# Third and fourth layer: the next weights' high parts copied by VectorE behind the last maxima, and GpSimd's last low part behind the last output group

## The chip, the cores and the metric

The kernel runs on all eight cores of one Trainium2 chip. Each core computes half of the queries of one batch element; the cores don't exchange anything. The metric is the device time of the slowest core in microseconds. Each core has TensorE (PE), VectorE (DVE), ScalarE (ACT), GpSimd (POOL) and SyncE (SP), each of which works through its own program in order and waits on semaphores for the others.

## What is computed

Four cross-attention layers, one behind the other. The first ends in an MLP, and so does the fourth. The change is in the code that the third and the fourth layer share. Cut to that, the reference is:

```python
# third layer: keys from a normalised context of 512 tokens, 16 heads of 16
Q = (hidden_states @ Wq.T).reshape(B, Tt, HEADS, HEAD_DIM).transpose(0, 2, 1, 3)
...
scores = jnp.einsum('bhtd,bhsd->bhts', Q, K) * scale
...
attn = jax.nn.softmax(scores, axis=-1)
out = jnp.einsum('bhts,bhsd->bhtd', attn, V)
out = out.transpose(0, 2, 1, 3).reshape(B, Tt, D)
out = out @ Wo.T
return hidden_states + jnp.tanh(gate) * out
# fourth layer: keys from the context and the stream (512 + 256 tokens), then an MLP of width 1024
attn_out = attn_out @ out_w + out_b + residual
out = rmsnorm(attn_out, postnorm_w)
out = jax.nn.gelu(out @ mlp_w1 + mlp_b1) @ mlp_w2 + mlp_b2
return out + residual
```

Products are in float32 precision, made of three products of a high and a low part each. So every weight matrix is split before it is used: a high part (the weight rounded to the type fp32r) and a low part (weight minus high part).

## The kernel before

`key_masked_attention` (L1774) is called twice, for the third layer (tiles named `l2...`, 256 queries, 512 keys) and for the fourth (`l3...`, 128 queries, 768 keys). Each call is one block of five hand-ordered engine programs. The 16 heads are worked in NG = 4 groups of four heads. A group has STEPS steps: four in the third layer, three in the fourth. The loop over G runs past the number of groups, so that stages of several groups lie in one round:

- Group G: TensorE makes scores (L1975), VectorE takes the negated maxima over the keys (L2184 to L2192).
- Group G-1: the maxima are turned (L1989), ScalarE copies them (`shift_copies`, L2113 and L2117), GpSimd subtracts for their low part (L1881), and SyncE moves both parts by DMA into rows of `q_stack` (L1859).
- Group G-2: TensorE makes the scores again, turned and shifted by the maxima (`scores_turned`, L2003, two banks per step out of a ring of three), ScalarE takes their exponential (L2107) and TensorE multiplies with the values (`av`, L2013).
- Group G-3: VectorE copies the sum out of its bank (`av_sb`, L2229), TensorE turns it back (`back`, L2023), ScalarE copies it (`back_sb`, L2140), VectorE takes the reciprocal of the denominators (L2237, in the program of the next round), GpSimd multiplies (`attn`, L1887).

The first `av` of a group waits for the `av_sb` of the group before it, as both use one bank. A `back_sb` waits for the `attn` of the group before it. Behind the last group TensorE runs five filling products whose result is not used (L41), turns `attn` (L2058), runs four more, and multiplies with the output weights. ScalarE and VectorE split `attn` in between (L2143, L2243).

In these rounds the weights of the next stage are split too, in pieces of 128x512: four pieces in the third layer (for the fourth), eight in the fourth (for the MLP). `SplitWeights.high` (L971 to L977) is ScalarE's copy to the high part, `SplitWeights.low` (L979 to L983) is GpSimd's subtraction, which waits for that piece's high part. Before the change they stand so in the rounds G = 3 to 6:

```python
if s % 3 == 1 and G >= 3:                                  # ScalarE, after an exponential
    next_weights.high(act, (2 * G - 6 + s // 3,) if s // 3 < 2 else ())
...
if G >= 3:                                                 # GpSimd, at the end of a round
    next_weights.low(pool, (2 * G - 6, 2 * G - 5))
```

GpSimd's round holds the shift's low part for group G-1, then `attn` of group G-4, then the two low parts.

Of the kernel before, what the change touches and what calls it, by code (L numbers as in the profile page):

```python
# [259 lines left out]
class FirstMlpInputs:  # L260
# [22 lines left out]
    def low(self, pool, i):  # L283
        pool.wait_ge(self.high_done, i + 1)
        pool.tensor_tensor(self.lo[:, i, :], self.raw[:, i, :], self.hi[:, i, :].bitcast(FP32), ALU.subtract).then_inc(self.low_done, 1)
# [672 lines left out]
class SplitWeights:  # L958
# [12 lines left out]
    def high(self, act, pieces):  # L971
        for i in pieces:
# [3 lines left out]
                act.wait_ge(self.loaded, 16 * len(self.sources))  # L976
            act.activation(self.hi[:, i, :], self.raw[:, i, :], ACT.Copy).then_inc(self.high_done, 1)  # L977

    def low(self, pool, pieces):  # L979
        for i in pieces:  # L980
            if i < self.pieces:
                pool.wait_ge(self.high_done, i + 1)
                pool.tensor_tensor(self.lo[:, i, :], self.raw[:, i, :], self.hi[:, i, :].bitcast(FP32), ALU.subtract).then_inc(self.split, 1)  # L983
# [734 lines left out]
NG = 4  # L1718
# [55 lines left out]
def key_masked_attention(nc, sh, sel, L, k_src, ready, small, dest, next_weights):  # L1774

    SK, KT, KU, SU, STEPS, NS, LQT, LQ = L.SK, L.KT, L.KU, L.SU, L.steps, L.NS, L.QT, L.Q
# [4 lines left out]
    with ExitStack() as ctx:  # L1781
# [89 lines left out]
        @block.gpsimd  # L1871
        def _(pool):
            pool.memset(values[:], 0.0).then_inc(values_blank, 1)
            pool.wait_ge(values_blank, 1)
            pool.memset(values[:, :, :, HD:HD + 1], 1.0).then_inc(values_blank, 1)
            for G in range(NG + 4):
                if 0 <= G - 1 < NG:
                    pool.wait_ge(shift_copied, G)
                    if G > 1:
                        pool.wait_ge(shift_loaded, (G - 1) * 32)  # L1880
                    pool.tensor_tensor(shift[1][:], shift_full[:], shift[0][:].bitcast(FP32), ALU.subtract).then_inc(shift_ready, 1)  # L1881
                if 0 <= G - 4 < NG:
                    done = G - 4
                    pool.wait_ge(inv_ready, done + 1)
                    at = done * 4 * HD
                    for t in range(LQT):
                        last = pool.tensor_tensor(attn[:, t, at:at + 4 * HD].rearrange("p (h d) -> p h d", h=4),  # L1887
                                                  back_sb[:, t, :].rearrange("p (h d) -> p h d", h=4)[:, :, 0:HD],
                                                  inv[:, t, :].rearrange("p (h o) -> p h o", o=1).broadcast_to([P, 4, HD]), ALU.mult)
                    last.then_inc(back_used, 1)  # L1890
                if G >= 3:
                    next_weights.low(pool, (2 * G - 6, 2 * G - 5))

        @block.tensor
        def _(pe):
# [164 lines left out]
            idle_products(pe, sh, sh.one(0), 4)  # L2060
            pe.wait_ge(attn_ready, KD)
            bank_free(pe, ("out", 0))
            at = slice(3 * D, 4 * D)
            for t in range(LQT):
                for k in range(KD):
# [4 lines left out]
        @block.scalar  # L2070
        def _(act):
            def high(x):
                if x[0] in ("v", "score"):
                    return
                if x[0] == "shift":
                    shift_copies(0)
                    return
                bank = job_bank(x)
                act.wait_ge(job_done, L.n_job[x] + 1)
                if x[0] == "x":  # L2080
                    last = act.activation(x_t[0][:], bank.rearrange("p (k q) -> p k q", k=KD), ACT.Copy)
                elif x[0] == "q":
                    for half in range(KD):
                        last = act.activation(q_part[0][:, half, :], bank[:, half * LQ:(half + 1) * LQ], ACT.Identity, bias=cols[:, half:half + 1])
                elif x[0] == "k":
                    _, kk, key, width = x
                    last = act.activation(k_part[0][:, kk, key:key + width], bank[:, 0:width], ACT.Identity, bias=cols[:, 2 + kk:3 + kk])
                elif x[0] == "sk":
                    G, piece = x[1:]
                    if piece == 2:  # L2090
                        last = act.activation(k_stack[G][:, :, 512:SK], bank.rearrange("p (h k) -> p h k", h=2), ACT.Identity, bias=sel.ones_k[:])
                    else:
                        last = act.activation(k_stack[G][:, piece, 0:512], bank, ACT.Identity, bias=sel.ones_k[:])
                else:
                    groups = slice(x[1], x[1] + 1) if LQT > 1 else slice(2 * x[1], 2 * x[1] + 2)
                    last = act.activation(q_stack[:, groups, :, :].rearrange("p g h q -> p (g h q)"), bank, ACT.Identity,
                                          bias=sel.ones_q[:], scale=L.scale)
                last.then_inc(act_done, 1)

            def exp(G, s):  # L2100
                act.wait_ge(st_done, G * NS + s + 1)
                n, half = unit_of(G, s // 2), s % 2
                if n >= 2:
                    act.wait_ge(av_done, (n - 1) * KU)
                heads = slice(2 * half + s // 2 % 2, 2 * half + s // 2 % 2 + 1) if SU == 2 else slice(2 * half, 2 * half + 2)
                to = pt[n % 2][:, heads, :, :].rearrange("p h k q -> p (h k q)")
                act.activation(to, t_bank(("st", G, s)), ACT.Exp).then_inc(exp_done, 1)  # L2107

            def shift_copies(G):
                act.wait_ge(shift_turned, G + 1)  # L2110
                if G:
                    act.wait_ge(shift_loaded, G * 32)
                act.activation(shift[0][:], shift_bank, ACT.Copy).then_inc(shift_high, 1)  # L2113
                if G:
                    act.wait_ge(shift_ready, G)
                act.wait_ge(shift_high, G + 1)
                act.activation(shift_full[:], shift_bank, ACT.Copy).then_inc(shift_copied, 1)  # L2117

            if with_norm:
                act.wait_ge(var_ready, 1)  # L2120
                act.activation(root[:], var[:], ACT.Sqrt).then_inc(root_ready, 1)
            act.wait_ge(sel.columns, 2)
            act.wait_ge(small.loaded, small.total)
            for x in L.jobs:
                high(x)
            if gated:
                act.activation(gate[:], gate[:], ACT.Tanh).then_inc(gate_ready, 1)
            for G in range(2, NG + 3):
                for s in range(NS):
                    if s == 2 and G - 1 < NG:  # L2130
                        shift_copies(G - 1)
                    if G - 2 < NG:
                        exp(G - 2, s)
                    if s % 3 == 1 and G >= 3:
                        next_weights.high(act, (2 * G - 6 + s // 3,) if s // 3 < 2 else ())
                if G - 3 >= 0:
                    act.wait_ge(back_done, G - 2)
                    if G - 3 > 0:
                        act.wait_ge(back_used, G - 3)
                    act.activation(back_sb[:], back_bank.rearrange("p (t q) -> p t q", t=LQT), ACT.Copy).then_inc(back_copied, 1)  # L2140
            for k in range(KD):
                act.wait_ge(turn_done, k + 1)
                act.activation(attn_hi[:, k], t_bank(("turn", k))[:, 0:LQ], ACT.Copy).then_inc(attn_high, 1)  # L2143

        @block.vector
        def _(dve):
# [76 lines left out]
            for G in range(2, NG + 4):  # L2223
                for step in range(STEPS):
                    if 0 <= G - 3 < NG and (G - 2) * STEPS + step == (G - 3) * STEPS + last_product:
                        dve.wait_ge(av_done, (G - 2) * KT)
                        if G - 3 > 0:
                            dve.wait_ge(back_done, G - 3)
                        dve.tensor_copy(av_sb[:], av_bank).then_inc(av_copied, 1)  # L2229
                    if G < NG:  # L2230
                        maxima(G, step)
                    if step == 0 and 0 <= G - 4 < NG:
                        done = G - 4
                        dve.wait_ge(back_copied, done + 1)
                        if done:
                            dve.wait_ge(back_used, done)
                        dve.reciprocal(inv[:], back_sb[:].rearrange("p t (h d) -> p t h d", h=4)[:, :, :, HD]).then_inc(inv_ready, 1)  # L2237

            for t in range(LQT):
                dve.tensor_tensor(dest[:, t, :], sh.xs[:, t, :], rows[:, D:2 * D], ALU.add).then_inc(bias_added, 1)  # L2240
# [128 lines left out]
```

## Time and profile before

| | |
|---|---|
| median of 3 runs | 549.38 us (547.74 to 553.05) |
| the profiled execution | 548.87 us; span of its slowest core (core 0) 547.1 us |
| the other cores' spans | 536.9 to 543.4 us |
| busy in the span | PE 92%, DVE 70%, ACT 58%, POOL 41% |
| third layer, last maximum to the turned outputs (core 0) | 451 to 466 us |
| fourth layer, last maximum to the turned outputs (core 0) | 511 to 525 us |

Times in rows are microseconds from the start of the span. A row of the timeline has the start, the length, engine, line, operation, output and inputs, shape and number of instructions, and in square brackets the idle time of the engine ahead of it with what ended it. Consecutive instructions of one line are merged. What limits a stage is read from the wait that ends last there, not from the shares of busy time.

### The profile page before, as it was taken

Reading aid. Unit: us, or ns where it says so; the run is one execution under the profiler, and the core shown is the slowest. Engines: PE = TensorE matmul, PEld = TensorE weight load, DVE = VectorE, ACT = ScalarE, POOL = GpSimd, SP = SyncE. Lnnn points to the kernel's source line nnn. Section 1 sums busy time; section 2 is a strip of 40 time slices with the busy share of each in tenths; the row PEclk is TensorE's granted clock in tenths of the full one; section 3 lists DMA queues with packets and bytes.
Section 4 is the critical chain, followed back from the end, with each engine's and each line's share of the span. In section 5 each row is a group of like instructions: output and inputs, shape, how many; then the busy total and the mean of one; then the engine's idle time right before and its main releaser. Section 6 shows DMA issues by size and latency. Waiting matters only on the chain. (4 is left out here: it accounts for less than half of the span.)

```text
span 547.1 us, 11115 instructions; the slowest of 8 cores (536.9 to 547.1 us)
## 1 busy us (share of the span) xinstructions
PE 501.8 (92%) x3853; PEld 395.9 (72%) x3853; DVE 381.6 (70%) x1033; ACT 319.2 (58%) x713; POOL 224.2 (41%) x308
## 2 busy tenths in 40 slices
PE   6899999999998699999997999999998898899886
PEld 6678899898887599998987786344446553667665
DVE  3499998899986788987785567678525881455325
ACT  3366766566754676666675444467754577254833
POOL 3067656655650676665487025142111023200530
PEclk8699999999999999999998998599999999989979
DMA  7941014121121011112200246201000010004000
GB/s 172 330 158 60 4 55 135 59 98 44 35 71 47 2 58 59 59 41 69 96 1 2 81 140 185 54 10 42 16 1 0 7 73 4 0 1 155 2 12 11
DMA packets 15755, 33.48 MB, mean 61 GB/s; under 512 B 2610, under 2 KB 7571, under 8 KB 15316
## 3 DMA queue, kind: packets, MB, share of 16 engines
q1 hardware_dynamic: 15268, 31.98, 18.8%
q10 hardware_dynamic: 432, 0.79, 0.6%
q8 instruction: 32, 0.52, 0.4%
q14 instruction: 23, 0.19, 0.1%
HBM read 29.76 MB, written 0.13 MB: 55 GB/s over the span
## 5 line engine op out<-in xcount | busy, mean ns | idle before, releaser
L456 POOL TENSOR_TENSOR probs<-probs,denom 128x512 f32<-128x512 f32 x64 | 66.7, 1042 | 56.8 <-DVE denom L862 56.5
L449 POOL TENSOR_TENSOR w_lo<-lent,w_hi 128x512 fp32r<-128x512 f32 x32 | 41.5, 1295 | 26.3 <-DVE w_hi L386 15.2
L851 DVE CUSTOM_DVE_ANT_0 junk<-bank,zeros,lk_logit 128x512 bf16<-128x512 f32 x64 | 47.6, 744 | 5.3 <-PE bank L35 3.6
L1617 DVE CUSTOM_DVE_ANT_0 l1masked<-bank,l1mask 128x512 f32<-128x512 f32 x64 | 41.5, 689 | 13.0 <-PE bank L1438 8.4
L728 ACT ACTIVATE probs<-bank,neg_max 128x512 f32<-128x512 f32 x64 | 44.0, 688 | 9.0 <-DVE neg_max L851 9.0
L868 DVE TENSOR_TENSOR pt_lo<-bank,pt_hi 128x512 fp32r<-128x512 f32 x64 | 43.6, 681 | 5.0 <-ACT pt_hi L739 4.9
L610 PE MATMUL bank<-ident,probs 128*128 128x128 f32 x256 | 39.5, 277 | 7.4 <-POOL probs L456 7.2
L1559 ACT ACTIVATE l1pt<-bank 128x512 f32<-128x512 f32 x64 | 34.7, 595 | 19.6 <-PE bank L1469 19.1
L739 ACT ACTIVATE pt_hi<-bank 128x512 fp32r<-128x512 f32 x64 | 38.1, 595 | 12.5 <-PE bank L610 12.5
L610 PEld LDWEIGHTS bank<-ident,probs 128*128 128x128 f32 x256 | 29.8, 141 | 15.7 <-POOL probs L456 11.8
L704 ACT ACTIVATE k_hi<-bank,cols 128x512 fp32r<-128x512 f32 x32 | 22.0, 688 | 31.2 <-PE bank L35 31.1
L33 PE MATMUL bank<-pt_hi,v_hi 128*128 128x256 f32 x128 | 38.4, 300 | 0.0
L33 PE MATMUL bank<-w_hi,ctx_hi 128*128 128x256 f32 x128 | 36.4, 284 | 0.1
L41 PE MATMUL bank<-ctx_hi 128*128 128x512 f32 x113 | 34.0, 440 | 2.4 <-PEq L1781 1.0
L34 PE MATMUL bank<-w_lo,ctx_hi 128*128 128x256 f32 x128 | 35.9, 280 | 0.0
L35 PE MATMUL bank<-w_hi,ctx_lo 128*128 128x256 f32 x128 | 35.9, 280 | 0.0
L34 PE MATMUL bank<-pt_lo,v_hi 128*128 128x256 f32 x128 | 35.9, 280 | 0.0
L35 PE MATMUL bank<-pt_hi,v_lo 128*128 128x256 f32 x128 | 35.8, 280 | 0.0
L860 DVE TENSOR_TENSOR denom<-total,learned_e 128x1 f32<-128x1 f32 x64 | 32.0, 501 | 3.3 <-ACT learned_e L731 3.3
L449 POOL TENSOR_TENSOR w_lo<-fcraw,w_hi 128x512 fp32r<-128x512 f32 x16 | 20.7, 1294 | 32.5 <-DVE w_hi L386 32.5
L884 DVE CUSTOM_DVE_ANT_0 lk_products<-fcraw,lent 128x128 f32<-128x128 f32 x64 | 29.8, 518 | 4.4 <-DMA lent<-in_lk_dram 4.4
L814 DVE SCALAR_TENSOR_TENSOR k_lo<-bank,cols,k_hi 128x512 fp32r<-128x512 f32 x32 | 23.6, 739 | 7.6 <-ACT k_hi L704 7.5
(417 smaller groups left out, 1592.1 us busy)
## 6 DMA issues: line engine op xcount, KB each, us to landing
lent<-in_kv_dram SPq DMA_DIRECT2D x15, 512.0 KB, 3.4
fcraw<-in_wq_dram SPq DMA_DIRECT2D x9, 256.0 KB, 4.4
wo_raw<-in_wo_dram SPq DMA_DIRECT2D x1, 2048.0 KB
wo_raw<-in_wo_dram SPq DMA_DIRECT2D x8, 256.0 KB, 3.7
fcraw<-in_fc_dram SPq DMA_DIRECT2D x2, 1024.0 KB, 7.7
fcraw<-in_l_w_dram SPq DMA_DIRECT2D x2, 1024.0 KB, 5.1
fcraw<-in_mlp_dram SPq DMA_DIRECT2D x2, 1024.0 KB, 6.3
fcraw<-in_wq_dram SPq DMA_DIRECT2D x1, 1536.0 KB, 19.2
```

The source lines that it names most:

```text
L33: pe.matmul(out, lh, rh, start=start, stop=False, **kw)
L34: pe.matmul(out, lh, rl, start=False, stop=False, **kw)
L35: return pe.matmul(out, ll, rh, start=False, stop=stop, **kw)
L449: pool.tensor_tensor(w_lo[:, p % 2, at:at + 2], raw, w_hi[:, p % 2, at:at + 2].bitcast(FP32), ALU.subtract).then_inc(w_split, 1)
L456: pool.tensor_tensor(probs[:, g % RING, :], probs[:, g % RING, :], denom[:, at].broadcast_to([P, S]), ALU.mult)\
L610: last = pe.transpose(t_bank(g)[:, s * P:(s + 1) * P], probs[:, g % RING, s * P:(s + 1) * P], sh.ident[:])
L728: act.activation(probs[:, g % RING, :], s_bank(g), ACT.Exp, bias=neg_max[:, at], scale=SC0, accum_out=total[:, at]).then_inc(exp_ready, 1)
L739: act.activation(pt_hi[:, u % 2, :, g % QT * P:(g % QT + 1) * P], t_bank(g).rearrange("p (s q) -> p s q", s=ST), ACT.Copy).then_inc(pt_hig ...
L851: dve.tensor_tensor_reduce(out=junk[:, g % 2, :], in0=s_bank(g), in1=zeros[:].broadcast_to([P, S]), scale=-SC0, scalar=lk_logit[:, qt, h:h ...
L868: dve.tensor_tensor(pt_lo[:, u % 2, :, part], t_bank(g).rearrange("p (s q) -> p s q", s=ST), pt_hi[:, u % 2, :, part].bitcast(FP32), ALU.s ...
L1559: act.activation(pt[n % 2][:, g, :, :], t_bank(("st", G, s)).rearrange("p (s q) -> p s q", s=2), ACT.Exp).then_inc(exp_done, 1)
L1617: dve.tensor_tensor_reduce(out=masked[:, n % 2:n % 2 + 1, :], in0=s_bank(n).rearrange("p (c k) -> p c k", c=1), in1=mask[:, qt:qt + 1, :], ...
```

## The change

The copies to the high parts leave ScalarE's program. VectorE makes them with `tensor_copy`: two behind the last maxima of the last group, and two more in each of the following steps, behind the reciprocal or the `av_sb` of that step. GpSimd's low parts stand as two in round 3, three in round 4, two in round 5 and the eighth behind the loop. TensorE waits for all low parts before the output product. In the third layer, which has four pieces, the steps for pieces 4 to 7 do nothing.

```diff
+    def high_copies(self, dve, pieces):
+        for i in pieces:
+            if i < self.pieces:
+                if i == 0:
+                    dve.wait_ge(self.loaded, 16 * len(self.sources))
+                dve.tensor_copy(self.hi[:, i, :], self.raw[:, i, :]).then_inc(self.high_done, 1)
...
-                if G >= 3:
-                    next_weights.low(pool, (2 * G - 6, 2 * G - 5))
+                if NG - 1 <= G < NG + 2:
+                    next_weights.low(pool, ((0, 1), (2, 3, 4), (5, 6))[G - NG + 1])
+            next_weights.low(pool, (7,))
...
             pe.wait_ge(attn_ready, KD)
             bank_free(pe, ("out", 0))
+            pe.wait_ge(next_weights.split, next_weights.pieces)
...
-                    if s % 3 == 1 and G >= 3:
-                        next_weights.high(act, (2 * G - 6 + s // 3,) if s // 3 < 2 else ())
...
                         dve.reciprocal(inv[:], back_sb[:].rearrange("p t (h d) -> p t h d", h=4)[:, :, :, HD]).then_inc(inv_ready, 1)
+                    copies = (G - NG) * STEPS + step + 1
+                    if 0 <= copies < 4:
+                        next_weights.high_copies(dve, ((0, 1), (2, 3), (4, 5), (6, 7))[copies])
```

VectorE's program in the fourth layer, from the last group's maxima to the third `av_sb`, before (`fchi<-fcraw` is a copy of a raw weight piece to its high part):

```order
L2188 TENSOR_REDUCE l3neg_parts<-bank 128x2 x2
L2192 TENSOR_REDUCE l3neg_max<-l3neg_parts 128x4
L2237 RECIPROCAL l3inv<-l3back_sb 128x4
L2229 COPY l3av_sb<-bank 128x128
L2237 RECIPROCAL l3inv<-l3back_sb 128x4
L2229 COPY l3av_sb<-bank 128x128
```

and in the changed kernel:

```order
L2195 TENSOR_REDUCE l3neg_parts<-bank 128x2 x2
L2199 TENSOR_REDUCE l3neg_max<-l3neg_parts 128x4
L984 CAST fchi<-fcraw 128x512 x2
L2244 RECIPROCAL l3inv<-l3back_sb 128x4
L984 CAST fchi<-fcraw 128x512 x2
L2236 COPY l3av_sb<-bank 128x128
L984 CAST fchi<-fcraw 128x512 x4
L2244 RECIPROCAL l3inv<-l3back_sb 128x4
L2236 COPY l3av_sb<-bank 128x128
```

Four copies now stand ahead of the second group's `av_sb`, and four more ahead of the reciprocal and the `av_sb` that follow. In the third layer it is four copies ahead of the second group's `av_sb`, and none behind it.

GpSimd's program in the fourth layer from the third shift's low part on (`last_lo<-fcraw,fchi` is a low part of a weight piece), before:

```order
L1881 TENSOR_TENSOR l3shift_lo<-l3shift_full,l3shift_hi 4x128 x3
L983 TENSOR_TENSOR last_lo<-fcraw,fchi 128x512 x2
L1881 TENSOR_TENSOR l3shift_lo<-l3shift_full,l3shift_hi 4x128
L1887 TENSOR_TENSOR l3attn<-l3back_sb,l3inv 128x64
L983 TENSOR_TENSOR last_lo<-fcraw,fchi 128x512 x2
L1887 TENSOR_TENSOR l3attn<-l3back_sb,l3inv 128x64
L983 TENSOR_TENSOR last_lo<-fcraw,fchi 128x512 x2
L1887 TENSOR_TENSOR l3attn<-l3back_sb,l3inv 128x64
L983 TENSOR_TENSOR last_lo<-fcraw,fchi 128x512 x2
L1887 TENSOR_TENSOR l3attn<-l3back_sb,l3inv 128x64
```

and in the changed kernel:

```order
L1888 TENSOR_TENSOR l3shift_lo<-l3shift_full,l3shift_hi 4x128 x3
L990 TENSOR_TENSOR last_lo<-fcraw,fchi 128x512 x2
L1888 TENSOR_TENSOR l3shift_lo<-l3shift_full,l3shift_hi 4x128
L1894 TENSOR_TENSOR l3attn<-l3back_sb,l3inv 128x64
L990 TENSOR_TENSOR last_lo<-fcraw,fchi 128x512 x3
L1894 TENSOR_TENSOR l3attn<-l3back_sb,l3inv 128x64
L990 TENSOR_TENSOR last_lo<-fcraw,fchi 128x512 x2
L1894 TENSOR_TENSOR l3attn<-l3back_sb,l3inv 128x64 x2
L990 TENSOR_TENSOR last_lo<-fcraw,fchi 128x512
```

The two low parts ahead of the last `attn` are gone from there: one has moved ahead of the second `attn`, one behind the last. In the third layer GpSimd's order is as it was.

## Rows read from the trace of the kernel before

**Rows 1.** Timeline of PE, end of the fourth layer: start us, length, engine, line, operation, [idle before].

```profile
512.92 0.64 PE L2013 MATMUL bank<-l3pt,l3values 128*32 128x128 f32 x16
514.26 0.66 PE L2003 MATMUL bank<-l3q_stack,l3k_stack 51*128 51x128 f32 x8 [0.69 <-ACT l3pt L2107]
...
518.82 0.66 PE L2003 MATMUL bank<-l3q_stack,l3k_stack 51*128 51x128 f32 x8 [0.26 <-ACT l3pt L2107]
...
521.14 0.65 PE L2013 MATMUL bank<-l3pt,l3values 128*32 128x128 f32 x16 [0.83 <-ACT l3pt L2107]
522.20 0.47 PE L2023 MATMUL bank<-ident,l3av_sb 128*128 128x128 f32 x1 [0.41 <-DVE l3av_sb L2229]
522.33 2.48 PE L41 MATMUL bank<-ctx_hi 128*128 128x512 f32 x5
525.16 0.69 PE L2058 MATMUL bank<-ident,l3attn 128*128 128x128 f32 x2 [0.36 <-POOL l3attn L1887]
```

**Rows 2.** Timeline of ACT there, a copy of weights between two exponentials.

```profile
519.98 0.62 ACT L977 ACTIVATE fchi<-fcraw 128x512 fp32r<-128x512 f32 x1
520.50 0.59 ACT L2107 ACTIVATE l3pt<-bank 128x512 f32<-128x512 f32 x1
```

**Rows 3.** Timeline of POOL there.

```profile
513.71 0.44 POOL L1881 TENSOR_TENSOR l3shift_lo<-l3shift_full,l3shift_hi 4x128 fp32r<-4x128 f32 x1 [1.35 <-ACT l3shift_full L2117]
...
522.17 2.69 POOL L983 TENSOR_TENSOR last_lo<-fcraw,fchi 128x512 fp32r<-128x512 f32 x2
524.82 0.29 POOL L1887 TENSOR_TENSOR l3attn<-l3back_sb,l3inv 128x64 f32<-128x64 f32 x1
```

**Rows 4.** Timeline of DVE there.

```profile
510.44 0.16 DVE L2192 TENSOR_REDUCE l3neg_max<-l3neg_parts 128x4 f32<-128x8 f32 x1
...
512.27 0.29 DVE L2229 COPY l3av_sb<-bank 128x128 f32<-128x128 f32 x1 [0.38 <-PE bank L2013]
```

**Rows 5.** Stretches on core 0: us, busy of PE, PEld, DVE, ACT, POOL, then PEclk, DMA share, GB/s.

```profile
522.00:529.00 7.00, 6.28 (x18) 4.59 (x18) 1.38 (x6) 1.06 (x4) 3.11 (x4) 0.51 0.00 0
```

**Rows 6.** Line 386, VectorE's copies of weights in the first layer: ns min/median/max.

```profile
L386 DVE CAST w_hi<-fcraw x16: 416/418/1479, 6.9 to 252.7; 128x512 fp32r<-128x512 f32 x16
```

**Rows 7.** Line 983, GpSimd's low parts: ns min/median/max.

```profile
L983 POOL TENSOR_TENSOR last_lo<-fcraw,fchi x8: 1262/1273/1462, 509.1 to 523.4; 128x512 fp32r<-128x512 f32 x8
```

**Rows 8.** Timeline of DVE, first layer, the longest of these copies.

```profile
28.10 1.48 DVE L386 CAST w_hi<-fcraw 128x512 fp32r<-128x512 f32 x1
```

**Rows 9.** Timeline of POOL at the same time.

```profile
28.00 1.30 POOL L449 TENSOR_TENSOR w_lo<-lent,w_hi 128x512 fp32r<-128x512 f32 x1 [8.97 <-ACT w_hi L384]
```

**Rows 10.** Timeline of DVE in the second layer, two operations with both inputs in SBUF.

```profile
330.88 3.46 DVE L1259 TENSOR_TENSOR l1mask_parts<-l1mask_parts 128x1024 f32<-128x1024 f32 x2
```

**Rows 11.** Timeline of POOL at the same time, two subtractions of 128x512.

```profile
331.26 4.21 POOL L1044 TENSOR_TENSOR normed_lo<-cnfull,normed_hi 128x512 fp32r<-128x512 f32 x2 [2.83 <-ACT normed_hi L1038]
```

**Rows 12.** Timeline of PE, end of the third layer.

```profile
454.28 0.50 PE L2003 MATMUL bank<-l2q_stack,l2k_stack 51*128 51x256 f32 x4 [0.90 <-ACT l2pt L2107]
454.71 0.64 PE L2013 MATMUL bank<-l2pt,l2values 128*32 128x256 f32 x8
...
457.02 0.51 PE L2003 MATMUL bank<-l2q_stack,l2k_stack 51*128 51x256 f32 x4
...
458.27 0.51 PE L2003 MATMUL bank<-l2q_stack,l2k_stack 51*128 51x256 f32 x4 [0.17 <-ACT l2pt L2107]
```

**Rows 13.** Timeline of DVE there.

```profile
449.85 1.29 DVE L2184 TENSOR_REDUCE l2neg_max<-bank 128x1 f32<-128x512 f32 x2 [0.22 <-PE bank L1975]
...
453.44 0.43 DVE L2229 COPY l2av_sb<-bank 128x256 f32<-128x256 f32 x1 [1.54 <-PE bank L2013]
```

**Rows 14.** Timeline of PEld (weight loads of PE), fourth layer.

```profile
515.76 0.52 PEld L2003 LDWEIGHTS bank<-l3q_stack,l3k_stack 51*128 51x128 f32 x8 [0.28 <-DMA l3q_stack<-l3shift_lo]
```

**Rows 15.** Timeline of PE on core 4, the same stage at a lower clock.

```profile
452.58 0.80 PE L2003 MATMUL bank<-l2q_stack,l2k_stack 51*128 51x256 f32 x4
...
454.31 0.79 PE L2003 MATMUL bank<-l2q_stack,l2k_stack 51*128 51x256 f32 x4
```

## The prediction

> **What bounds the kernel now.** The page gives PE 92% busy, but the change touches only the ends of two stages, so I read the timelines of each engine there, and in them the wait that ends last.
>
> In the last steps of the fourth layer TensorE waits for ScalarE: 0.69 us ahead of the step at 514.26 and 0.83 us ahead of the last `av` at 521.14 [rows 1]. One ScalarE copy of weights stands in such a wait: it starts at 519.98, and the exponential behind it at 520.50, so a copy costs 0.52 us of ScalarE's time [rows 2]. Behind the last group GpSimd still has two low parts, 2.69 us from 522.17 on, and the last `attn` follows only at 524.82 [rows 3]. That looks like 1.5 us to win, as the low parts are not needed yet. The rows of TensorE say otherwise: behind `back` at 522.20 it runs five filling products until 522.33 + 2.48 = 524.81, and then waits for GpSimd for only 0.36 us [rows 1]. So the backlog of GpSimd costs 0.36 us, and whatever is to be won beyond that must bring `back` forward, which waits for `av_sb`, which waits for the last `av`. VectorE is nearly idle here: the last maximum ends at 510.44 + 0.16 = 510.60, and an `av_sb` takes 0.29 us [rows 4]. The filling products are long because the granted clock is 0.51 from 522 to 529 us [rows 5], the lower of its two levels.
>
> **The price of a copy on VectorE.** The same copy (128x512, f32 to fp32r) stands in the first layer: 418 ns median, 1479 at most [rows 6]. A low part takes 1273 ns on GpSimd [rows 7]. The longest copy started at 28.10 and ended at 29.58 [rows 8]; GpSimd had a subtraction of the same shape under way from 28.00 to 29.30 [rows 9]. So the copy ran only when GpSimd was done, in the last 0.28 us. The first layer's order mostly keeps copies and subtractions apart; this change puts them side by side. How two queues share is seen in the second layer: VectorE's two operations run from 330.88 to 334.34 [rows 10], GpSimd's two from 331.26 to 335.47 [rows 11], 1.67 us longer than two of 1.27. GpSimd ended 1.13 us, about one operation, behind VectorE. Had VectorE gone first with both, it would be 2.54; had GpSimd, it would have ended first. They took turns. I take this for the change: a copy that meets low parts waits for one of them, then takes 0.28 us, and the next low part waits for it.
>
> Here a rule of the Trainium skill speaks against the change. "SBUF — State Buffer", section "Who interferes with whom", says that a copy in VectorE's two-port mode and a GpSimd instruction exclude each other for a whole instruction. The trace agrees at 28.10 (1.48 us instead of 0.42). By the median row alone, 0.42 a copy, the sum would be that of the first rival below; by this rule it is the sum that follows.
>
> **Fourth layer, worked out.** Pieces 0 and 1 follow the last maximum: 510.60 + 2 x 0.42 = 511.44 [rows 4, 6]. GpSimd starts low part 0 then and ends at 512.71. The reciprocal fits in, but piece 2 waits: 512.99. Low part 1 ends at 514.26, piece 3 at 514.54. Only then comes the second group's `av_sb`, to 514.83 instead of 512.56. Queued behind it on TensorE is the first `av` of the third group: 514.85 instead of 512.92 [rows 1]. Its step follows 0.6 later, at 515.45 instead of 514.26: **1.2 late**, although ScalarE, which held that step before, is now free. The third shift's low part, 513.71 before [rows 3], comes behind low part 1 and piece 3, at 514.54: 0.8 late, less than the 1.2.
>
> Pieces 4 to 7 take turns with the shift (0.44), `attn` (0.29), and low parts 2 and 3: 515.26, 515.83, 517.38, 518.93. The reciprocal (0.2) and the third `av_sb` follow at 519.4. On it hangs the first `av` of the fourth group, and behind that the step that was at 518.82 [rows 1]: 519.4 + 0.6 = 520.05, again 1.2 late. Behind it ScalarE has no copy between its two exponentials: 0.52 less [rows 2]. So the last `av` is at 521.14 + 1.2 - 0.5 = 521.8, and `back` at 522.9 instead of 522.2.
>
> GpSimd goes on with low part 4 (520.2), `attn`, low parts 5 and 6 (523.0), `attn` (523.3) and, when the reciprocal is there, the last `attn` at about 524.4. TensorE's filling products end at 524.81 + 0.7 = 525.5, so they cover it, and the 0.36 us wait is gone. The turn starts at 525.5 instead of 525.16: **+0.35 us**. Low part 7 ends at 525.7, and the output product, which now waits for it, comes over 2 us behind the turn: this wait costs nothing. If GpSimd were 2 us later, it would cost what exceeds that.
>
> **Third layer, worked out.** Four pieces. The last maximum ends at 449.85 + 1.29 = 451.14, some 0.2 sooner without the copies, since VectorE waited 0.22 there [rows 13]. Pieces 0, 1 until 451.76; low part 0, 453.03; piece 2, 453.31; low part 1, 454.58; piece 3, 454.86; `av_sb` (0.43) 455.28, where it started at 453.44 before [rows 13]. The first `av` of the next group is at 455.3 instead of 454.71: 0.6 late. Of that, some 0.25 us are taken up, as the steps behind it no longer wait for a copy on ScalarE. The 0.90 us wait for ScalarE ahead of 454.28 [rows 12] shrinks, but TensorE then only waits at the `av`. So the step of 457.02 [rows 12] comes about 457.4: **+0.35 us**. From there on nothing of the change is left in this layer.
>
> **The sum.** 0.35 + 0.35 = 0.7 us longer. The profiled execution took 548.87 us, so 549.6 us. It lies 0.5 below the median of the runs (549.38); on that median it would be 550.1.
>
> **Rivals.**
> *The copies don't meet GpSimd, or cost little where they do* (the median of [rows 6] speaks for it, [rows 8 to 11] against). Then VectorE is done with its pieces in time. In the third layer two copies of 0.52 go ahead of the second last group's steps: 1.0 us less. In the fourth layer the steps of the last group could hardly start sooner, as the step of 515.76 already waits for the DMA of the shift's low part [rows 14], and GpSimd makes that behind two low parts now too (511.44 + 2.54 + 0.44 = 514.4 against 514.15). So 0.1 less there, and 0.52 less ahead of the last `av`: 0.6. In sum 1.6 us less: 547.3. If TensorE's clock is at its upper level in the tail as well, the five filling products halve, the 1.5 us of GpSimd's backlog count, and it is 3 us: 545.9.
>
> *TensorE's clock falls in the new waits* (the slower side). TensorE stands for over 1 us more ahead of the `av` at 514.85, and similarly in the third layer. On core 4 the four products of a third-layer step take 0.80 us, at the lower level of the clock, and the steps stand 1.73 us apart (452.58 and 454.31 [rows 15]); on core 0 they take 0.51 and stand 1.25 apart (457.02 and 458.27 [rows 12]): 0.48 us a step. A fall that takes in all of the last five or six steps costs up to 2.8 us. It decides if it strikes the slowest core, whose clock before fell only at 522 us [rows 5]: 549.6 + 2.8 = 552.4. "TensorE: Matmul & The Clock Gate", Part 1, of the Trainium skill says that the array is throttled by default and that activity releases it; the row on core 4 agrees that a stage of short products can lose its clock, and whether longer waits make it more likely no row before shows.
>
> *The work on ScalarE was all hidden and so is the new work*: no change, 548.9. The waits for ScalarE speak against it [rows 1, 12].
>
> **How the numbers follow.** The forecast (turns, clock as before) 55%, little contention 22%, clock falls 15%, all hidden 8%. The predicted time is 549.6 us. The forecast itself may be off by 1 us either way. The range of 546.6 to 552.4 leaves out the best corner of the first rival and what lies beyond the second one. 1% is 5.5 us, about what a measurement of this kernel can tell from no change. No case reaches it in either direction; what is left is for runs that scatter (547.74 to 553.05 before): faster 0.03, same 0.92, slower 0.05.
>
> **What would show it.** VectorE's copies 2 to 7 in the fourth layer should be far longer than 0.42 us, several of 1.3 to 1.6, each ending about 0.3 us behind a low part. The second group's `av_sb` should come some 4 us behind the last maximum instead of 1.7, and TensorE's wait ahead of the third group's first `av` should be put down to it. `back` of the last group should lie some 0.7 us later, counted from the last maximum, and the turn of `attn` should no longer wait for GpSimd. Copies of 0.42 us throughout would prove the step on turns wrong, and the time should then be 546 to 547.5. A granted clock of 0.5 ahead of the last `av` on the slowest core would bring in the second rival. A wait of the output product for GpSimd would show my cover of low part 7 wrong.

## The result and the profile after

The changed kernel takes 554.11 us (median of 18 runs, 551.79 to 569.82). The kernel before, run beside it, takes 552.43 us, 3 us more than the median that the prediction started from. The ratio is 1.0072, with a 95% interval of 1.0047 to 1.0096: 0.7% slower, about 4.0 us (0.0072 x 552.43). That lies within 1%, as forecast, but both the time and the loss are above the range: even on the median shown before, 549.38 x 1.0072 = 553.3 us. Medians here and below are over all executions, while ratios leave out those in which cores ran visibly longer at a lower granted clock, so a ratio need not be the quotient of the two medians beside it.

The profiled execution of the changed kernel took 556.22 us; its slowest core is core 4 with a span of 554.4 us. The mean granted clocks of its cores are 0.933 to 0.957, where before they were 0.955 to 0.981.

VectorE on core 4, fourth layer, from the last maximum on (columns as in the rows before; answers to [rows 4]):

```profile
517.83 0.16 DVE L2199 TENSOR_REDUCE l3neg_max<-l3neg_parts 128x4 f32<-128x8 f32 x1
517.90 0.75 DVE L984 CAST fchi<-fcraw 128x512 fp32r<-128x512 f32 x2
518.57 0.17 DVE L2244 RECIPROCAL l3inv<-l3back_sb 128x4 f32<-128x4 f32 x1
518.66 2.83 DVE L984 CAST fchi<-fcraw 128x512 fp32r<-128x512 f32 x2
521.41 0.28 DVE L2236 COPY l3av_sb<-bank 128x128 f32<-128x128 f32 x1
521.61 5.28 DVE L984 CAST fchi<-fcraw 128x512 fp32r<-128x512 f32 x4
...
526.90 0.26 DVE L2236 COPY l3av_sb<-bank 128x128 f32<-128x128 f32 x1
```

GpSimd there, with the same columns (answers to [rows 3]):

```profile
518.40 2.80 POOL L990 TENSOR_TENSOR last_lo<-fcraw,fchi 128x512 fp32r<-128x512 f32 x2 [2.40 <-DVE fchi L984]
521.16 0.63 POOL L1888 TENSOR_TENSOR l3shift_lo<-l3shift_full,l3shift_hi 4x128 fp32r<-4x128 f32 x1
521.76 0.28 POOL L1894 TENSOR_TENSOR l3attn<-l3back_sb,l3inv 128x64 f32<-128x64 f32 x1
522.01 2.50 POOL L990 TENSOR_TENSOR last_lo<-fcraw,fchi 128x512 fp32r<-128x512 f32 x2
...
533.62 1.28 POOL L990 TENSOR_TENSOR last_lo<-fcraw,fchi 128x512 fp32r<-128x512 f32 x1
```

The first two copies, alone, take 0.75 us together; the next two, beside low parts, 2.83; the last four 5.28. The line's own row (count, then ns at least, median and at most; answers to [rows 6]) shows a copy of 3.19 us:

```profile
L984 DVE CAST fchi<-fcraw x8: 413/922/3187, 517.9 to 526.5; 128x512 fp32r<-128x512 f32 x8
```

TensorE there (answers to [rows 1]):

```profile
519.10 0.66 PE L2011 MATMUL bank<-l3q_stack,l3k_stack 51*128 51x128 f32 x8
521.83 0.64 PE L2021 MATMUL bank<-l3pt,l3values 128*32 128x128 f32 x16 [2.07 <-DVE l3av_sb L2236]
...
524.27 1.11 PE L2011 MATMUL bank<-l3q_stack,l3k_stack 51*128 51x128 f32 x8
525.32 1.08 PE L2021 MATMUL bank<-l3pt,l3values 128*32 128x128 f32 x16
526.33 1.11 PE L2011 MATMUL bank<-l3q_stack,l3k_stack 51*128 51x128 f32 x8
...
532.18 0.48 PE L2031 MATMUL bank<-ident,l3av_sb 128*128 128x128 f32 x1 [0.41 <-DVE l3av_sb L2236]
...
534.06 0.38 PE L2066 MATMUL bank<-ident,l3attn 128*128 128x128 f32 x2
...
535.22 0.38 PE L33 MATMUL bank<-fclo,l3attn_hi 128*128 128x256 f32 x1
```

TensorE waits 2.07 us for the late `av_sb`. From 524.27 on, 2.4 us behind the end of that wait, its eight products take 1.11 us instead of 0.66. The same happens in the third layer. There TensorE waits 0.39 us for ScalarE and, after 0.5 us of work, 0.89 us for `av_sb`; before, a single wait of 0.90 us for ScalarE stood in this place (answers to [rows 12]):

```profile
456.73 0.51 PE L2011 MATMUL bank<-l2q_stack,l2k_stack 51*128 51x256 f32 x4 [0.39 <-ACT l2pt L2116]
458.12 0.93 PE L2021 MATMUL bank<-l2pt,l2values 128*32 128x256 f32 x8 [0.89 <-DVE l2av_sb L2236]
...
463.07 0.80 PE L2011 MATMUL bank<-l2q_stack,l2k_stack 51*128 51x256 f32 x4
463.79 1.08 PE L2021 MATMUL bank<-l2pt,l2values 128*32 128x256 f32 x8
464.80 0.79 PE L2011 MATMUL bank<-l2q_stack,l2k_stack 51*128 51x256 f32 x4
```

These steps stand 1.73 us apart, as on core 4 before [rows 15], against 1.25 at the upper level [rows 12]. The granted clock by stretch (stretch and length, busy us of PE, PEld, DVE, ACT, POOL, then PEclk) shows the lower level, 1.2 GHz, in both; [rows 5] had it only at the very end:

```profile
460.00:470.00 10.00, 10.00 (x72) 4.03 (x74) 0.83 (x3) 5.79 (x12) 1.99 (x5) 0.50 0.01 2
...
522.00:532.00 10.00, 9.77 (x130) 6.82 (x122) 5.50 (x8) 4.68 (x10) 6.94 (x8) 0.56 0.01 2
```

Each stage is measured on each core from the end of its last maximum to the end of its output on VectorE. On core 4 that is 454.14 to 477.90 us in the third layer and 517.99 to 536.81 in the fourth. Cores of one profiled execution each, in us:

| kernel | third layer | fourth layer |
|---|---|---|
| before | 19.3 on seven, 22.4 | 17.4 to 17.5 on five, 18.8 to 18.9 on three |
| after | 19.4 on two, 20.8, 22.6 to 23.8 on five | 18.8 to 20.2 on all eight |
| mean, after less before | +2.0 | +1.6 |

The two means make 3.6 us, close to the 4.0 of the ratio. The cores' spans in these two executions differ by more, 7.2 us in the mean. Of that, 2.4 lie ahead of the last maximum of the third layer, where the change has moved no more than two ScalarE copies and two low parts, and 1.25 between the stages, where it has touched nothing. One execution each does not say why; the last section tells what the clock did between the stages.

### The profile page after: what moved, and what is told of

The parts are those of the page before. It is cut to its first block and busy times, and to the rows that moved or that the text cites. A ratio compares the mean times of both kernels' runs of the same rounds, so it can differ in the third digit from the quotient of the medians.

```text
span 554.4 us, 11115 instructions; the slowest of 8 cores (543.4 to 554.4 us)
## 1 busy us (share of the span) xinstructions
PE 508.9 (92%) x3853; PEld 399.0 (72%) x3853; DVE 393.0 (71%) x1045; ACT 314.0 (57%) x701; POOL 225.0 (41%) x308
## 3 DMA queue, kind: packets, MB, share of 16 engines
q1 hardware_dynamic: 15268, 31.98, 18.3%
## 5 line engine op out<-in xcount | busy, mean ns | idle before, releaser
L739 ACT ACTIVATE pt_hi<-bank 128x512 fp32r<-128x512 f32 x64 | 38.1, 595 | 12.3 <-PE bank L610 12.3
L33 PE MATMUL bank<-pt_hi,v_hi 128*128 128x256 f32 x128 | 38.6, 302 | 0.0
```

The source lines that it names most:

```text
L33: pe.matmul(out, lh, rh, start=start, stop=False, **kw)
L739: act.activation(pt_hi[:, u % 2, :, g % QT * P:(g % QT + 1) * P], t_bank(g).rearrange("p (s q) -> p s q", s=ST), ACT.Copy).then_inc(pt_hig ...
```

## The experiments

Three theories stood. *Clock*: the new waits are small in themselves, but TensorE's clock falls behind them. *Wait*: the late `av_sb` costs its own time. *Port*: the root of both is that copies and low parts meet.

**1. Filling products in the new waits.** To the changed kernel:

```diff
+FILL = {"l2": {(2, 0): 4}, "l3": {(2, 0): 8, (3, 0): 4}}
...
                     for x in products_due((G - 2) * STEPS + step):
+                        idle_products(pe, sh, sh.one(0), FILL[L.name].get(x, 0))
                         av(*x)
```

> The changed kernel with filling products on TensorE ahead of the av that waits: four in the third layer, eight and four in the fourth. The copies still meet the low parts and TensorE's work is as late as in the changed kernel, but the engine is not idle there. Theory that most of the loss is the clock that falls in the new wait, and little of it the wait itself: the clock stays up in the third layer's end on at least six cores (it fell on six in the changed kernel), that stage takes 19.3 to 19.8 us on them instead of 22.6, the fourth layer's about 18, and the ratio to the kernel before is 0.997 to 1.003. Rival (the waits themselves are the loss, the clock goes along): filling them changes nothing, 1.005 to 1.009.

547.34 us beside 549.51; ratio 0.994 (0.9903 to 0.9978). VectorE's copies are as late as in the changed kernel (2.84 us for the second pair). TensorE on core 3, fourth layer:

```profile
505.52 2.09 PE L41 MATMUL bank<-ctx_hi 128*128 128x512 f32 x8
507.67 0.64 PE L2024 MATMUL bank<-l3pt,l3values 128*32 128x128 f32 x16
508.24 0.66 PE L2014 MATMUL bank<-l3q_stack,l3k_stack 51*128 51x128 f32 x8
...
516.69 1.40 PE L41 MATMUL bank<-ctx_hi 128*128 128x512 f32 x5
```

And its clock in that stage (1.00), beside core 3 of the changed kernel without fillers (0.73), in one row each:

```profile
500.00:519.00 19.00, 17.75 (x257) 12.72 (x245) 14.01 (x25) 11.42 (x28) 12.47 (x14) 1.00 0.01 2
```

```profile
507.00:526.00 19.00, 16.52 (x201) 11.87 (x200) 11.84 (x21) 9.11 (x22) 12.15 (x13) 0.73 0.01 2
```

The fourth layer takes 17.1 us on all eight cores, the third 19.5 to 19.6 on six (on the other two, 21.4 and 22.8, the clock had fallen ahead of the stage). In the mean over the cores the two stages together take 37.3 us, against 41.3 in the changed kernel and 37.7 before. So the `av` stays 2 us late, useful work starts no sooner, and yet the whole loss in the two stages is gone: it was the clock. That the ratio is below 1 (0.997 to 1.003 was expected) is more than the stages explain: they account for 0.5 us of the 0.6%, and where the rest comes from, one profiled execution does not show.

**2. Fillers in the kernel before**, in its waits for ScalarE (3 in the third layer, 3 and 3 in the fourth, fewer than in run 1), show whether filling pays by itself.

> The kernel before with filling products on TensorE where it waited for ScalarE: three ahead of an av in the third layer's second last round, three ahead of the first av of the third group and three ahead of the last av in the fourth. It tells whether filling helped the changed kernel because the change had brought a fall of the clock, or because filling is worth as much in any version. Theory: the kernel before lost its clock only at the very end of the fourth layer, so 0.997 to 1.000. Rival: as much as in the changed kernel (1.3% less than without), 0.987 to 0.990.

551.42 us beside 551.29, with too few runs for an interval. The third layer takes 19.3 us on all cores, the fourth 17.5 on five and 18.9 to 19.0 on three: as before. Yet the fillers do hold the clock at the five products behind `back`: they take 1.40 us on all cores, where they took 2.33 to 2.48. What that saves goes into the wait for GpSimd's last `attn`, 1.49 us instead of 0.36 (core 0):

```profile
523.42 1.40 PE L41 MATMUL bank<-ctx_hi 128*128 128x512 f32 x5
526.31 0.66 PE L2062 MATMUL bank<-ident,l3attn 128*128 128x128 f32 x2 [1.49 <-POOL l3attn L1890]
```

So filling by itself brings nothing that can be seen as long as GpSimd keeps its old order. In run 1 it repairs what the change did to the clock; that its fourth layer is shorter than before takes the new order of GpSimd too, which alone gives the same 17.1 us in the mean (run 7).

**3. Low parts one round later**, so that VectorE's copies find GpSimd free:

```diff
-                if NG - 1 <= G < NG + 2:
-                    next_weights.low(pool, ((0, 1), (2, 3, 4), (5, 6))[G - NG + 1])
-            next_weights.low(pool, (7,))
+                if NG <= G < NG + 2:
+                    next_weights.low(pool, ((0, 1, 2), (3, 4, 5))[G - NG])
+            next_weights.low(pool, (6, 7))
```

> The change with GpSimd's low parts started one round later, behind the last shift's low part: three in round 4, three in round 5, two behind the last output group. VectorE's copies stay where the change put them and find GpSimd free. Theory (copies and low parts take turns, so the second av_sb comes late, TensorE stands, and its clock falls): nearly all copies take 0.42 us, the second av_sb of the fourth layer starts within 2.3 us of the last maximum (3.6 in the changed kernel), TensorE waits less than 0.5 us ahead of the first av of the third group (2.07 in the changed kernel), the clock falls in the third layer's end on at most two cores (six in the changed kernel, one before), and the time is 0.3 to 1.2% below the changed kernel, 0.998 +- 0.004 of the kernel before. Rival (the eight copies on VectorE, or the lack of work on ScalarE, cost the time whatever GpSimd does): the ratio to the kernel before stays at 1.005 to 1.009.

> The kernel with the low parts one round later once more, beside the one with fillers on the same chip. If its gain is real, the ratio to the kernel before lies in 0.984 to 0.993 again, and the third layer from the last maximum to its output takes 18.6 us on most cores. If the first measurement was helped by chance, the ratio lies above 0.995.

It was measured twice: 544.3 us beside 549.51, ratio 0.9887 (0.9844 to 0.9929), and 547.47 beside 551.56, ratio 0.9985 (0.9937 to 1.0034). The intervals don't overlap: the first gain was not repeated, and against the kernel before, anything from a loss of 0.3% to a gain of 1.6% is left open. It also shows that a ratio measured once is less sure than its interval says, so the stage times carry more of the argument here than the ratios. Against the changed kernel (1.0072) this version wins both times. The copies take 0.42 us now (second measurement, core 0):

```profile
L984 DVE CAST fchi<-fcraw x8: 397/420/424, 508.3 to 510.9; 128x512 fp32r<-128x512 f32 x8
L984 DVE CAST fclo<-fcraw x4: 382/420/422, 451.0 to 452.1; 128x512 fp32r<-128x512 f32 x4
```

In that execution the third layer takes 18.6 us on seven cores (20.6 on one), 0.7 less than before. So the root is the meeting: with copies and low parts kept apart, the same copies on VectorE bring neither the late `av_sb` (in the fourth layer it starts 1.33 us behind the last maximum, 1.67 before) nor, on seven cores, the fall in the third layer. That it is a port they meet on is argued and not shown; the traces show that one waits for the other. In the fourth layer four copies in a row held GpSimd instead: VectorE and, in the second fence, GpSimd.

```profile
509.87 1.43 DVE L984 CAST fchi<-fcraw 128x512 fp32r<-128x512 f32 x4
```

```profile
510.36 1.23 POOL L1888 TENSOR_TENSOR l3shift_lo<-l3shift_full,l3shift_hi 4x128 fp32r<-4x128 f32 x1 [4.02 <-ACT l3shift_full L2126]
```

The shift's low part takes 1.23 us instead of 0.44 [rows 3], TensorE waits 0.8 us for its DMA, and the fourth layer takes 16.6 us on four cores but 17.2 on three and 18.3 on one; on these four the clock fell.

**4. Run 3 with three fillers in that wait** (`idle_products(pe, sh, sh.one(0), 3)` ahead of the last group's first step, fourth layer).

> The kernel with GpSimd's low parts one round later, and three filling products (0.25 us each at the upper level of the clock) ahead of the fourth layer's first step of the last group, where TensorE stood 0.79 us for the DMA of the shift's low part. If that wait is what still lets the clock fall there, the steps behind it (1.11 us for eight products at the lower level, 0.66 at the upper) and the five filling products (2.48 us at the lower) run at the upper level: from the last maximum to the fourth layer's output 16.0 to 16.6 us on all cores, where the kernel without the fillers has 16.6 to 18.2, and 0.5 to 1 us less in all. If the clock falls for another reason, the stage stays at 17.2 on most cores.

549.24 us beside 551.56; ratio 0.9946 (0.9897 to 0.9996). TensorE on core 4 has the fillers where the wait was, and its steps stay at the upper level:

```profile
510.96 0.96 PE L41 MATMUL bank<-ctx_hi 128*128 128x512 f32 x3
511.85 0.66 PE L2011 MATMUL bank<-l3q_stack,l3k_stack 51*128 51x128 f32 x8
512.44 0.65 PE L2021 MATMUL bank<-l3pt,l3values 128*32 128x128 f32 x16
513.29 0.66 PE L2011 MATMUL bank<-l3q_stack,l3k_stack 51*128 51x128 f32 x8 [0.20 <-ACT l3pt L2118]
```

The fourth layer takes 16.6 us on seven cores and 17.0 on one, so the wait was what let the clock fall there. The time itself is not below that of run 3, against the expectation: on four cores, from the layer's output to the end takes 18.4 to 19.9 us instead of 17.6, with a new fall of the clock in the MLP on three of them. What was won in the stage is partly given back behind it.

**5. The last four copies kept behind the shift's low part** (run 3, with `dve.wait_ge(shift_ready, NG)` ahead of pieces 4 to 7, and low part 6 ahead of the last `attn`).

> The version with low parts one round later, with two mends: VectorE's copies 4 to 7 of the fourth layer wait until the last shift's low part is done (in that version four copies in a row kept GpSimd's shift waiting 0.8 us), and the seventh low part goes ahead of the last attn, so that one instead of two low parts stands ahead of the output product (TensorE waited 1.2 us for them on core 0). Theory: the last shift's low part takes 0.45 us, TensorE's 0.8 us wait for that DMA nearly goes, the fourth layer's end takes 15 to 16 us where the clock stays (16.6 in that version, 17.5 before), ratio to the kernel before 0.983 to 0.990. Rival (those waits are covered by others): 0.988 to 0.992, as that version.

A miss: 550.81 us beside 551.29, with no interval. The shift's low part is 0.45 us again, but now the copies meet three low parts in a row (core 5, VectorE and then GpSimd):

```profile
509.10 5.19 DVE L984 CAST fchi<-fcraw 128x512 fp32r<-128x512 f32 x4 [0.90 <-POOL l3shift_lo L1888]
```

```profile
509.29 3.71 POOL L990 TENSOR_TENSOR last_lo<-fcraw,fchi 128x512 fp32r<-128x512 f32 x3
```

GpSimd's three take 3.71 us, the price of three alone; VectorE's first copy waits for all of them, and ends 4.19 us behind its start. TensorE waits 1.94 us for the next `av_sb`, and its clock falls; the fourth layer takes 17.6 to 18.0 us on all cores, where 15 to 16 was expected.

**6. The fourth layer's part alone, and the third layer's part alone** (in the changed kernel, the other layer keeps ScalarE's copies and GpSimd's old order, by `if L.name == ...` at each of the edits).

> The change in the fourth layer alone; the third keeps ScalarE's copies and GpSimd's order. By the profiles the end of the third layer became 2.0 us longer in the mean over the cores, that of the fourth 1.6, and the stretch between them, which the change does not touch, 1.25. If each layer's new waits cost for themselves: ratio 1.003 to 1.005, third layer's end at 19.3 us again on all but one or two cores, and the stretch between them back at 38.6. If the third layer carries nearly all: 1.000 to 1.002. If the fourth does: 1.006 or more.

> The change in the third layer alone; the fourth keeps ScalarE's copies and GpSimd's order. The counterpart of the change in the fourth alone, which was 1.003 times the kernel before. Theory (each layer's new wait lets the clock fall for itself): the third layer's end takes about 22.6 us on most cores instead of 19.3, the fourth's 17.5 or 18.9 as before, ratio 1.002 to 1.006. Rival (the third layer costs nothing by itself): 0.998 to 1.001.

Fourth alone: 551.9 us beside 549.51, ratio 1.0029 (0.9995 to 1.0062), fourth layer 18.8 to 20.5 us, third 19.3 on all cores. Third alone: 554.99 beside 551.29, ratio 1.0055 (1.0022 to 1.0088), third layer 22.6 to 23.8 us on four cores, 20.6 on two, 19.4 on two; fourth 17.4 to 17.5 on all. Each stage shows its loss where its part of the change stands, and not where it doesn't. The two excesses sum to 0.8%, as much as the whole change costs within these intervals, though that of the fourth alone just reaches down to no loss.

**7. GpSimd's part alone** (kernel before, with the new order of the low parts and TensorE's wait for them; copies stay on ScalarE).

> The kernel before with the change's order of low parts on GpSimd (two, three, two, and the last behind the last output group) and TensorE's wait for them; the copies stay on ScalarE. My account of the tail: GpSimd's backlog at the end cost 0.36 us where the filling products are long, so the ratio to the kernel before is 0.998 to 1.001. Rival (the backlog of two low parts was worth its 1.5 us): 0.997 or less, with the turn of the last outputs 1.5 us sooner behind the last maximum. If this part carries the loss, 1.005 or more.

548.37 us beside 549.51; ratio 1.0019 (0.9975 to 1.0063): nothing that can be told in the whole. In the stage, the last `attn` ends 13.9 us behind the last maximum instead of 14.5, and the fourth layer takes 16.8 to 17.2 us. So this half of the change is sound: on core 0 TensorE waits neither for the last low parts ahead of the output product nor for `attn`.

**8. A late `av_sb` without the port** (kernel before, with VectorE reductions from PSUM whose result is unused ahead of the second group's `av_sb`: four in the third layer, three in the fourth).

> The kernel before with idle work on VectorE and nothing else: four reductions of a bank (0.65 us each) ahead of the second av_sb of the third layer, three in the fourth, so that this copy starts about 3.4 us behind the last maximum, as in the changed kernel, instead of 2.3 and 1.7. No copy meets GpSimd. Theory (a late av_sb by itself makes TensorE stand, and its clock falls): the clock falls in the third layer's end on at least five cores and ahead of the last group in the fourth, ratio 1.004 to 1.010. Rival (the sharing of the port with GpSimd costs in some other way): 0.999 to 1.003.

553.09 us beside 551.29; ratio 1.0016 (0.9975 to 1.0058), in the rival's range and not in that of the theory, but too wide to decide. In the fourth layer the `av` waits 1.01 us on all eight cores. On core 1 the clock falls behind it:

```profile
507.58 0.65 PE L2017 MATMUL bank<-l3pt,l3values 128*32 128x128 f32 x16 [1.01 <-DVE l3av_sb L2233]
...
510.02 1.11 PE L2007 MATMUL bank<-l3q_stack,l3k_stack 51*128 51x128 f32 x8
```

The fourth layer takes 20.3 us on three cores, 19.1 on one and 17.7 to 17.9 on four. So a late copy alone can bring the clock down, without any meeting of copies and low parts, though not on every core. In the third layer six cores stay at 19.3. That is no test of the theory, as the late copy cost TensorE no wait there: ScalarE, which still has its copies, held it for 0.90 us as before, and the `av` followed without waiting (core 2):

```profile
455.15 0.50 PE L2007 MATMUL bank<-l2q_stack,l2k_stack 51*128 51x256 f32 x4 [0.90 <-ACT l2pt L2111]
455.61 0.64 PE L2017 MATMUL bank<-l2pt,l2values 128*32 128x256 f32 x8
```

## Why the prediction was wrong

- **The step that failed** is the last word of "the forecast (turns, clock as before)". The clock did not stay as before: it fell to its lower level behind the new waits, on six of eight cores in the third layer and on all in the fourth. The cause was in the text as the second rival, "TensorE's clock falls in the new waits", with 15% where it should have led. Run 1 shows it: with the clock kept up and the same late `av_sb`, the loss in both stages is gone.
- **The price of that rival** was put together wrongly as well. "Up to 2.8 us" is near the third layer's 22.6 less 19.3 = 3.3 us, but it was counted for one stage. In the fourth the eight products of a step also go from 0.66 to 1.11 us, the steps from 1.44 us apart (run 4, 511.85 to 513.29) to 2.06 (524.27 to 526.33), and all cores are hit, the slowest one too. That the rival's sum, 552.4 - 548.87 = 3.5 us, is near the measured 4.0 is luck: it leaves out one stage and adds 0.7 us for turns.
- **The price of a copy beside a low part** was right: pieces 2 and 3 took 1.42 and 1.48 us, the second `av_sb` ended 521.69 - 517.99 = 3.70 us behind the last maximum (some 4 were forecast, 1.96 before by [rows 4]), and TensorE's wait ahead of the next `av` is put down to it. The rule of the Trainium skill's "SBUF — State Buffer", section "Who interferes with whom", that the two exclude each other for a whole instruction, holds here too.
- **"They took turns"** was only half right. It held for pieces 2 and 3. But piece 4, begun at 521.61, ended 3.19 us later, behind the end of the shift's low part, an `attn` and two low parts that followed each other without a gap; in run 5 it sat out three low parts. The same section says that whoever issues first gets the pair of ports; these rows differ from that, as by its start the copy (521.61) stood ahead of the `attn` (521.76) and the low parts (from 522.01) that passed it, and the measurement decides. It changed little here: the third `av_sb` ended 527.16 - 517.99 = 9.17 us behind the last maximum, against 519.4 - 510.60 = 8.8 in the working.
- **The two terms of +0.35 us.** In the third layer the two cores whose clock held took 19.4 us against 19.3: +0.07, not +0.35. In the fourth, with the clock held by fillers, it is 17.1 against 17.4 to 17.5: 0.3 to 0.4 less instead of 0.35 more. `back` then comes 12.8 us behind the last maximum on all cores (run 1), 1.2 later than before and not 0.7, but the five products behind it take 1.40 us where they took 2.48 [rows 1], and GpSimd's new order lets that be used. Without the fall of the clock the change would be no loss in these stages. So the forecast of "within 1%" came true by luck: neither +0.35 was there, and what was there was not in the sum.
- **`back` and the end.** `back` of the last group was to come 522.9 - 510.60 = 12.3 us behind the last maximum; on core 4 it came 532.18 - 517.99 = 14.2 behind. TensorE's wait for the last `attn` is gone (534.06) and the output product doesn't wait for low part 7 (535.22), both as forecast; but low part 7 ended, at 534.90, only 0.3 us ahead of that product, where some 1.8 us was forecast (525.5 + 2 - 525.7).
- **The level.** The kernel before came out at 552.43 us here, 3 more than in the runs shown, and the range allowed for no such shift. But without it the time would still be 553.3, above the range.

## What to carry to other kernels

Where TensorE runs short products, price a new wait by the clock that may fall behind it, in every stage and on every core, and not by its own length: here waits of 0.9 and 2.1 us were followed by a fall that cost some 3.3 and 1.3 to 2.8 us a stage on most of the cores hit. Before moving copies from ScalarE to VectorE, see what GpSimd does at that moment; one round of difference in GpSimd's order decided whether the change lost time. And a filler in such a wait is a cheap test of the clock: in run 1 the late `av_sb` stayed where it was and only the clock changed. Look then at what the next wait takes back, as in run 2.

## What was not expected of the hardware

- Instructions of GpSimd that follow without a gap can keep a waiting VectorE copy out for several of them: 3.19 us in the changed kernel, and 4.19 in run 5 on core 5. Copies that follow without a gap do the same to GpSimd: the shift's low part took 1.23 us instead of 0.45 in run 3.
- A wait of one length does not decide the clock. In the second measurement of run 3, the same wait of 0.8 us ahead of the last group's first step was followed by the lower level on four cores and not on the other four. In the third layer of the changed kernel the two cores that kept the clock had the same wait of 0.9 us for `av_sb` as the six that lost it. Between the two stages, where the change touches nothing, a stretch took 38.6 us on seven cores before and 40.1 on one; in the changed kernel it took 38.6 on two, 40.1 on four and 41.4 to 41.5 on two. On the cores with the longer stretch the granted clock falls to 0.50 some 16 to 24 us behind the third layer's output, on the others it stays at 1.00 all through; what brings it down there on some cores is open.
